# The first block of a gated cross-attention kernel: K projected before Q, four outputs at a time, the context loaded ahead of x

## The chip, the cores and the metric

The kernel runs on one core of a Trainium2 chip. The metric is the device time of one execution in microseconds (us). Five engines work beside each other and meet only at semaphores: TensorE (PE, with its weight loads shown as PEld), VectorE (DVE), ScalarE (ACT), GpSimd (POOL) and SyncE (SP), which here only issues transfers. All transfers of the part looked at here are issued by SP, in program order, and each issue stands behind the waits of the ones before it.

## The reference, cut to what matters

```python
x = x + tanh(g_xattn) * attention(layernorm(x), ctx, ctx)      # x, ctx: 4096 tokens x 1024
#   Q = layernorm(x) @ Wq.T + bq ; K = ctx @ Wk.T + bk ; V = ctx @ Wv.T + bv
#   for each token: score[h, g] = Q[h] . K[g] over the 16 heads of that token,
#   softmax over g, attn[h] = sum_g weight[h, g] * V[g], then @ Wo.T + bo
x = x + tanh(g_ffn) * moe(layernorm(x))                          # 64 experts, top 6, capacity 512
```

The attention is over the 16 heads of one token, so a block of tokens needs nothing of another block. All weights are the same for every block.

## The kernel before

The program has three phases: attention, routing with the output projection, and the experts. The change touches the first phase alone, and of it the first of 16 blocks.

**Tiles.** A block is 256 tokens. Every matrix product is done in three products of 16 bit halves: a number is split into a high and a low half (hi and lo), and hi*hi, hi*lo and lo*hi are summed. So each operand has to be split before PE can use it: ACT makes the high half by a copy, DVE or POOL subtracts it to make the low one. Weights come in as 24 pieces of 128 rows x 1024 (512 KB each; 8 of Wq, 8 of Wk, 8 of Wv) into a staging buffer `late` of four pieces. `split_w` on ACT makes the high half of a piece, `split_w` on DVE the low half, and only then may SP overwrite the staging place: piece m waits in `first()` of SP (line 334) until the low half of piece m-4 is made. The 24 pieces are loaded and split once, beside the first block.

**Block and units.** A block has 16 outputs of Q and K (128 channels x 256 tokens each, 8 of Q and 8 of K) and 4 outputs of V (128 tokens x 512 channels). An output of Q or K is 8 x 3 = 24 matmuls (`project`, lines 713 to 736), one of V is 24 matmuls that are twice as wide. The outputs go round four PSUM banks, `proj_ps0` to `proj_ps3`; a bank is free when ACT (even heads) and DVE (odd heads) have both copied it out with the bias (`keep`, lines 478 and 580). After that `split_qk` on ACT and DVE makes its halves. Every engine walks through a block in 24 chunks (`n`), and what stands in chunk n on an engine is fixed by the text of its `step`. In block 0 chunk n of ACT and DVE also holds `split_w(8 + n)`, ahead of `keep(n)`:

```python
for n in range(CHUNKS):
    if proj and not attend and n < 2 * KC:
        split_w(KC + n)
    if proj and n < QKC:
        keep(b, n)
```

**The input x.** A block of x (1 MB) is loaded, its mean and variance are taken on DVE (`moment`, lines 562 to 568), the root on POOL (`deviation`), the norm on DVE (line 573), its high half on ACT (line 476) and its low half on DVE (line 578), both into `xw`. Then a transposing transfer turns the 128-token half into `xt` (`turn`, line 289). That is done for two halves t = 0, 1, which share `xw`: the second high half waits until the first transfer has read it. Within a block this is done for the next block, at the chunks that the lists `STATS`, `XHI`, `XLO` and `XTURN` name.

**The context.** `ctx_t` (already transposed in memory) is loaded by `load_ctx` (1 MB), split by ACT into `ct_hi` (line 459) and by POOL into `ct_lo` (line 406). K and V need both.

**Order.** Before block 0, `first()` on SP loads x, the small vectors, the weight pieces in the order Wq, Wk, Wv and, between them, issues the two transposes of x and the context. PE starts with the 8 outputs of Q, waiting piece by piece in its first output only; K waits for all of the pieces of Wk, V for all of Wv:

```python
if first and o == 0 and n > 0:
    pe.wait_ge(w_lo_made, n + KC)
```

From block 1 on, PE also does the scores and the weighted sums of the block before, between the outputs.

Of the kernel before, what the change touches and what calls it, by code (L numbers as in the profile page):

```python
# [94 lines left out]
XHI = [6, 11]  # L95
XLO = [7, 12]
XTURN = [8, 13]
WO_SPLIT = 10
STATS = [3, 4]
# [17 lines left out]
def freed(b, j):  # L117

    if j >= BANKS:
        return b.times(UNITS, j - BANKS + 1)  # L120
    last = max(i for i in range(UNITS) if i % BANKS == j)
    return b.times(UNITS, last + 1 - UNITS)


def attention_phase(nc, persistent, gains, wq_wo, x, ctx_t, w_qkv, b_qkv, b_v, w_o, v_dram, attn_dram):
    ident, gates, apart = persistent["ident"], persistent["gates"], persistent["apart"]
    with ExitStack() as ctx:
# [105 lines left out]

        stage_wo = [x_in[:, i] for i in range(2)] + [
# [21 lines left out]
        def part_of_qk(i, b, n):  # L256
            head = 2 * (n % KC)
            return qk[i][:, b.base % 2, n // KC, :, head:head + 2]
# [14 lines left out]
        with nc.Block() as block:  # L273
            @block.sync
            def _(sp):
# [7 lines left out]
                def turn(b, t):  # L283
# [3 lines left out]
                    sp.wait_ge(projected, b.times(UNITS, KC - UNITS))  # L287
                    sp.sem_inc(apart, 1)
                    sp.dma_start_transpose(xt[:, :, :, t * P:(t + 1) * P].rearrange("p w k t -> p (w k) t"),
                                           xw[:].rearrange("p w d -> p (w d)")).then_inc(x_turned[t], 16)  # L290
# [62 lines left out]
                def step(b, proj, attend, more):  # L353
# [9 lines left out]
                    for n in range(CHUNKS):  # L363
                        if proj and n >= QKC and ends(n):
                            store_v(b, unit(n) - QKC)
                        if more and n in XTURN:
                            turn(b.plus(1), XTURN.index(n))
# [9 lines left out]
            def _(pool):  # L377
# [51 lines left out]
                def first():  # L429
                    for t in range(2):  # L430
                        deviation(Step(0), t)

                def step(b, proj, attend, more):
# [4 lines left out]
                    if proj:  # L438
                        split_ctx(b)
                    for n in range(CHUNKS):  # L440
                        if more and n in STATS:
                            deviation(b.plus(1), STATS.index(n))
# [11 lines left out]
            def _(act):  # L454
# [6 lines left out]
                def split_w(m):  # L461
                    act.wait_ge(w_landed[m % 4], 16 * (m // 4 + 1))
                    act.activation(w_hi[m // KC][:, m % KC, :], stage_w[:, m % 4, :], ACT.Copy, scale=SCALE
# [8 lines left out]
                def split_x(b, t):  # L472
                    act.wait_ge(x_normed, b.times(2, t + 1))

                    act.wait_ge(x_turned[1 - t], b.times(16, 16 * t))
                    act.activation(xw[:, 0], x_in[:, t], ACT.Copy).then_inc(x_hi_made, 1)

                def keep(b, n):
# [4 lines left out]
                    for half in range(2):  # L483
                        last = act.activation(kept(n, half, 0),  # L484
                                              proj_ps[n % BANKS][0:HD, half * P:(half + 1) * P], ACT.Identity,
                                              bias=bias[0:HD, n:n + 1], scale=1.0 / SCALE)
# [30 lines left out]
                def first():  # L517

# [4 lines left out]
                    split_x(Step(0), 0)  # L523
                    for m in range(KC):
                        split_w(m)
                        if m == 4:
                            split_x(Step(0), 1)
                    act.wait_ge(bias_landed, 16)

                def step(b, proj, attend, more):  # L530
                    if proj:
                        split_ctx(b)
                    for n in range(CHUNKS):
                        if proj and not attend and n < 2 * KC:

                            split_w(KC + n)
# [15 lines left out]
                        if more and n in XHI:  # L552
                            split_x(b.plus(1), XHI.index(n))

# [3 lines left out]
            def _(dve):  # L558
# [17 lines left out]
                def split_x(b, t):  # L576
                    dve.wait_ge(x_hi_made, b.times(2, t + 1))
                    dve.tensor_tensor(xw[:, 1], x_in[:, t], xw[:, 0], ALU.subtract).then_inc(x_lo_made, 1)

                def keep(b, n):  # L580
# [4 lines left out]
                    for half in range(2):  # L585
                        last = dve.tensor_scalar(kept(n, half, 1),  # L586
                                                 proj_ps[n % BANKS][HD:P, half * P:(half + 1) * P],
                                                 1.0 / SCALE, bias[HD:P, n:n + 1], ALU.mult, ALU.add)
# [15 lines left out]
                def split_w(m):  # L604
                    dve.wait_ge(w_hi_made, m + 1)
                    dve.scalar_tensor_tensor(w_lo[m // KC][:, m % KC, :], stage_w[:, m % 4, :], SCALE,  # L606
# [1226 lines left out]
```

## Time and profile before

| | |
|---|---|
| time, median of three runs | 3173.38 us (3172.43, 3173.38, 3179.69) |
| time of the profiled execution | 3170.95 us |
| its span, first to last instruction | 3169.2 us |
| PE busy | 2986.0 us (94%) |
| DVE busy | 2214.7 us (70%) |
| ACT, POOL busy | 1346.0 us (42%), 1372.6 us (43%) |
| mean granted clock of PE | 0.977 of full |

How to read it: the engines are in order, so each row of a timeline starts when its engine is free and its waits are met; the bracket at its end says how long the engine had been idle and who released it. Times are counted from the start of the span. A matmul's shown duration overlaps the next one's, so the pace of PE is read from the distance between starts or between two releases. The granted clock is a share of full speed: 1.00 is 2.4 GHz, 0.50 is 1.2 GHz. In the page's 40 slices PE is busy 5 and 8 tenths of the first two and 9 tenths or more of nearly all others.

### The profile page before, as it was taken

What the parts mean: (1) busy time and instruction counts of PE and PEld (TensorE: products, weight loads), DVE (VectorE), ACT (ScalarE), POOL (GpSimd) and SP (SyncE); (2) the same over time, 40 slices, a digit from 0 to 9 for tenths busy, and PEclk for the clock granted to TensorE, in tenths of its full rate; (3) what the DMA queues carried; (4) which work ended last, traced back from release to release, by engine and by line L of the source; (5) the groups of instructions that cost most, each with busy time, mean ns of one, the idle gap of its engine ahead of it and who ended that gap; (6) DMA issues with size and microseconds to landing.
All of it is one profiled execution on the core that took longest, in us unless ns stands there. A gap on an engine that the chain in (4) does not pass through costs nothing. (4 is left out here: it accounts for less than half of the span.)

```text
span 3169.2 us, 62918 instructions
## 1 busy us (share of the span) xinstructions
PE 2986.0 (94%) x21248; PEld 1813.3 (57%) x21248; DVE 2214.7 (70%) x3818; ACT 1346.0 (42%) x2172; POOL 1372.6 (43%) x1316
## 2 busy tenths in 40 slices
PE   5899999999999994999999969999999999999996
PEld 4677777777777762444444425555555555555552
DVE  6677777777777776777777755666666666666663
ACT  4444444444444442111111105555555555555552
POOL 1222222222222212445555544666666666666663
PEclk9999999999999996999999989999999999999998
DMA  7333334333333335444444427999999999999996
GB/s 235 78 88 84 88 88 107 98 85 87 85 87 85 87 97 177 123 140 139 134 139 133 138 80 217 269 282 278 265 275 276 264 281 280 278 286 270 284 273 138
DMA packets 433545, 546.48 MB, mean 172 GB/s; under 512 B 230391, under 2 KB 328695, under 8 KB 433376
## 3 DMA queue, kind: packets, MB, share of 16 engines
q1 hardware_dynamic: 353504, 309.12, 32.0%
q0 software_dynamic: 79872, 235.06, 31.7%
q8 instruction: 112, 1.84, 0.2%
q14 instruction: 57, 0.47, 0.1%
HBM read 340.27 MB, written 203.88 MB: 172 GB/s over the span
## 5 line engine op out<-in xcount | busy, mean ns | idle before, releaser
L1559 POOL DMA_INDIRECT out<-outs,target x256 | 402.3, 1572 | 296.2 <-ACT outs L1636 237.0
L1657 DVE TENSOR_TENSOR ext_lo<-eturn_ps,ext_hi 128x1024 f16<-128x1024 f32 x254 | 311.1, 1225 | 266.3 <-ACT ext_hi L1606 258.6
L1530 POOL DMA_INDIRECT rows<-rows_dram,index x256 | 355.2, 1388 | 120.7 <-POOL index L1526 59.4
L1606 ACT ACTIVATE ext_hi<-eturn_ps 128x1024 f16<-128x1024 f32 x254 | 260.1, 1024 | 220.6 <-PE eturn_ps L1720 164.1
L733 PE MATMUL proj_ps<-xt,wq_wo_hi 128*128 128x256 f16 x1024 | 280.5, 274 | 28.0 <-DMA xt<-xw 27.3
L1720 PE MATMUL eturn_ps<-ident,rows 128*128 128x128 f32 x2032 | 268.4, 275 | 28.5 <-DMA rows<-rows_dram,index 24.4
L733 PE MATMUL proj_ps<-ct_hi,wk_wv_hi 128*128 128x256 f16 x1024 | 280.2, 274 | 8.0 <-issue 8.0
L734 PE MATMUL proj_ps<-xt,wq_wo_hi 128*128 128x256 f16 x1024 | 280.3, 274 | 1.1 <-issue 1.1
L1720 PEld LDWEIGHTS eturn_ps<-ident,rows 128*128 128x128 f32 x2032 | 224.5, 141 | 97.6 <-DVE ext_lo L1657 50.1
L735 PE MATMUL proj_ps<-xt,wq_wo_lo 128*128 128x256 f16 x1024 | 280.2, 274 | 0.0
L734 PE MATMUL proj_ps<-ct_lo,wk_wv_hi 128*128 128x256 f16 x1024 | 280.0, 273 | 0.0
L735 PE MATMUL proj_ps<-ct_hi,wk_wv_lo 128*128 128x256 f16 x1024 | 280.0, 273 | 0.0
L1636 ACT ACTIVATE outs<-edown_ps,weight 128x512 f32<-128x512 f32 x256 | 176.0, 687 | 235.6 <-PE edown_ps L1745 222.8
L1702 DVE TENSOR_SCALAR outs<-edown_ps,weight 128x512 f32<-128x512 f32 x256 | 192.1, 751 | 115.3 <-PE edown_ps L1745 103.9
L484 ACT ACTIVATE whole<-proj_ps,bias 64x128 f32<-64x128 f32 x512 | 183.8, 359 | 187.8 <-PE proj_ps L735 183.3
L417 POOL TENSOR_TENSOR sc<-sc,neg_max 128x256 f32<-128x256 f32 x64 | 45.0, 703 | 449.0 <-DVE neg_max L626 449.0
L1081 POOL DMA_INDIRECT table_dram<-record,entry x192 | 204.2, 1063 | 76.3 <-issue 51.9
L586 DVE TENSOR_SCALAR whole<-proj_ps,bias 64x128 f32<-64x128 f32 x512 | 182.3, 356 | 69.3 <-PE proj_ps L735 57.2
L1651 DVE SCALAR_TENSOR_TENSOR ew_lo<-ew_in,ew_hi 128x2048 f16<-128x2048 f32 (+1 forms) x128 | 223.8, 1748 | 0.3 <-ACT ew_hi L1593 0.3
L749 PE MATMUL proj_ps<-wk_wv_hi,ct_hi 128*128 128x512 f16 x512 | 195.7, 382 | 12.0 <-DVE wk_wv_lo L606 12.0
L1319 PE MATMUL o_ps<-wq_wo_hi,at_hi 128*128 128x512 f16 x512 | 195.1, 381 | 11.8 <-DVE at_lo L1173 10.4
L1743 PE MATMUL edown_ps<-ew_hi,h_hi 128*128 128x512 f16 x512 | 194.7, 380 | 4.3 <-ACT outs L1636 4.3
(179 smaller groups left out, 7307.5 us busy)
## 6 DMA issues: line engine op xcount, KB each, us to landing
ew_in<-w_up SPq DMA_DIRECT2D x64, 1024.0 KB
ew_in<-w_down SPq DMA_DIRECT2D x64, 512.0 KB
x_in<-x SPq DMA_DIRECT2D x16, 1024.0 KB, 5.7
c_in<-ctx_t SPq DMA_DIRECT2D x16, 1024.0 KB, 7.9
v_dram<-vt SPq DMA_DIRECT2D x64, 256.0 KB, 2.0
late<-v_dram SPq DMA_DIRECT2D x32, 512.0 KB, 8.3
attn_dram<-attn SPq DMA_DIRECT2D x64, 256.0 KB, 2.0
a_in<-attn_dram SPq DMA_DIRECT2D x32, 512.0 KB, 4.0
```

Of the source, the lines that this page charges most:

```text
L733: pe.matmul(out, wh, hi[:, k, :], start=(k == 0), stop=False)
L734: pe.matmul(out, wh, lo[:, k, :], start=False, stop=False)
L735: last = pe.matmul(out, wl, hi[:, k, :], start=False, stop=(k == KC - 1))
L749: pe.matmul(proj_ps[j % BANKS][:], ch, wh, start=(k == 0), stop=False)
L1081: pool.indirect_dma_start(out=table_dram, out_offset=bass.IndirectOffsetOnAxis(ap=entry[:, par, k:k + 1], axis=0), in_=record[:, par, k, : ...
L1319: pe.matmul(to, stationary(0, c), moving(0, c), start=(c == 0), stop=False)
L1530: pool.indirect_dma_start(out=rows[:, par * TPE + k, :], out_offset=None, in_=rows_dram, in_offset=bass.IndirectOffsetOnAxis(ap=index[:, p ...
L1559: pool.indirect_dma_start(out=out, out_offset=bass.IndirectOffsetOnAxis(ap=target[:, k:k + 1], axis=0), in_=outs[:, k, :], in_offset=None, ...
L1606: act.activation(xt_hi[:, e.base % 2, :, k * P:(k + 1) * P], turned_ps(e, k), ACT.Copy).then_inc(xt_hi_made, 1)
L1651: dve.scalar_tensor_tensor(w_lo[w], w_in[w], SCALE, w_hi[w], ALU.mult, ALU.subtract).then_inc(w_lo_made[part], 1)
L1657: dve.tensor_tensor(xt_lo[:, e.base % 2, :, cols], turned_ps(e, k), xt_hi[:, e.base % 2, :, cols], ALU.subtract).then_inc(xt_lo_made, 1)
L1720: last = pe.transpose(turned_ps(e, k)[:, c, :], rows[:, par * TPE + k, c * P:(c + 1) * P], ident[:])
```

## The change

Block 0 alone is done differently; from block 1 on every engine runs the instructions of before.

- The weight pieces are loaded and split in the order Wk, Wq, Wv, and block 0 projects K, then Q, then V (`unit_at` maps a position in block 0 to the output it makes).
- The context is the first transfer, then two pieces, then x, then the other pieces. The context is split by ACT and POOL ahead of everything else.
- The first four outputs of K, and later the first four of Q, are made together: for each piece k PE does the three products of all four outputs (`project_as_weights_come`), so the four banks have to be free at once, and the four outputs are complete together. The other four outputs of each are made one after the other as before.
- Ten pieces rather than eight are split before the chunks begin, and chunk n of block 0 holds piece 10 + n, up to chunk 13.
- The preparation of x of block 0 is spread between the splits of the pieces, and its second half is written to `vt` (free until V); ACT's wait for the first transpose is gone there.
- The preparation of x of block 1 is moved to later chunks of block 0 (the table `X_AT_FIRST`), behind the last of the pieces. The transposes of block 1 are issued in SP's chunks 17 and 21, among the stores of V, and wait for the first 16 outputs of block 0 rather than the first 8.

```diff
+X_AT = {"stats": (3, 4), "norm": (5, 6), "hi": (6, 11), "lo": (7, 12), "turn": (8, 13)}
+X_AT_FIRST = {"stats": (11, 12), "norm": (13, 14), "hi": (15, 19), "lo": (16, 20), "turn": (17, 21)}
+EARLY_W = 10
...
+def opening(b):
+    return b.register is None and b.base == 0
+def unit_at(b, n):
+    return (n + KC) % QKC if opening(b) and n < QKC else n
...
+        def xw_of(b, t):
+            if opening(b) and t == 1:
+                return vt[:].rearrange("p u k w d -> p (u k w d)").rearrange("p (w d) -> p w d", w=2)
+            return xw[:]
...
# SP: turn
-                    sp.wait_ge(projected, b.times(UNITS, KC - UNITS))
+                    sp.wait_ge(projected, QKC if b.register is None and b.base == 1 else b.times(UNITS, KC - UNITS))
# SP: first
-                    load_x(Step(0))
-                    sp.dma_start(gates[:, 2:4], gains.to_broadcast([P, 2])).then_inc(gains_landed, 16)
-                    sp.dma_start(bias[:], b_qkv).then_inc(bias_landed, 16)
-                    sp.dma_start(bias_v[:], b_v.to_broadcast([P, D])).then_inc(bias_v_landed, 16)
+                    load_ctx(Step(0))
                     for m in range(CHUNKS):
 
                         sp.wait_ge(w_lo_made, max(m - 3, 0))
-                        sp.dma_start(stage_w[:, m % 4, :], w_qkv[m * P:(m + 1) * P, :]).then_inc(w_landed[m % 4], 16)
+                        c = unit_at(Step(0), m)
+                        sp.dma_start(stage_w[:, m % 4, :], w_qkv[c * P:(c + 1) * P, :]).then_inc(w_landed[m % 4], 16)
+                        if m == 1:
+                            load_x(Step(0))
                         if m == 3:
+                            sp.dma_start(bias[:], b_qkv).then_inc(bias_landed, 16)
+                            sp.dma_start(gates[:, 2:4], gains.to_broadcast([P, 2])).then_inc(gains_landed, 16)
+                        if m == KC - 1:
+                            sp.dma_start(bias_v[:], b_v.to_broadcast([P, D])).then_inc(bias_v_landed, 16)
+                        if m == KC + 2:
                             turn(Step(0), 0)
-                        if m == KC - 1:
+                        if m == KC + 3:
                             turn(Step(0), 1)
-                            load_ctx(Step(0))
-                        if m == CHUNKS // 2:
+                        if m == QKC:
                             load_x(Step(1))
...
# ACT: first (DVE's splits the same ten pieces, moment at m = 1, 2, norm at 3, 4, split_x at 5, 7)
+                    split_ctx(Step(0))
+                    for m in range(EARLY_W):
+                        split_w(m)
+                        if m in (5, 7):
+                            split_x(Step(0), (m - 5) // 2)
...
# ACT and DVE: step
-                        if proj and not attend and n < 2 * KC:
-                            split_w(KC + n)
+                        if opening(b) and n < CHUNKS - EARLY_W:
+                            split_w(EARLY_W + n)
...
# PE
+                def project_as_weights_come(b, n):
+
+                    input_ready(b, n)
+                    for i in range(BANKS):
+                        freed_bank(b, n + i)
+                    for k in range(KC):
+                        pe.wait_ge(w_lo_made, n + k + 1)
+                        for i in range(BANKS):
+                            products(b, n + i, k)
...
-                        if proj and n < QKC:
+                        if opening(b) and n % KC == 0 and n < QKC:
+                            project_as_weights_come(b, n)
+                        elif opening(b) and n % KC < BANKS and n < QKC:
+                            continue
+                        elif proj and n < QKC:
                             project(b, n)
```

PE at its second group of outputs. Before, its program after seven of the eight pieces of the first output (bank 0) runs into the second output (bank 1):

```order
L733 MATMUL proj_ps0<-xt,wq_wo_hi 128x256 [waits w_lo_made]
L734 MATMUL proj_ps0<-xt,wq_wo_hi 128x256
L735 MATMUL proj_ps0<-xt,wq_wo_lo 128x256
L733 MATMUL proj_ps1<-xt,wq_wo_hi 128x256 [waits odd_kept,even_kept]
L734 MATMUL proj_ps1<-xt,wq_wo_hi 128x256
L735 MATMUL proj_ps1<-xt,wq_wo_lo 128x256
L733 MATMUL proj_ps1<-xt,wq_wo_hi 128x256
```

After the change, at the border of the first and the second piece (line 757 is what was 733, `ct_hi` and `ct_lo` are the context's halves):

```order
L757 MATMUL proj_ps3<-ct_hi,wk_wv_hi 128x256
L758 MATMUL proj_ps3<-ct_lo,wk_wv_hi 128x256
L759 MATMUL proj_ps3<-ct_hi,wk_wv_lo 128x256
L757 MATMUL proj_ps0<-ct_hi,wk_wv_hi 128x256 [waits w_lo_made]
L758 MATMUL proj_ps0<-ct_lo,wk_wv_hi 128x256
L759 MATMUL proj_ps0<-ct_hi,wk_wv_lo 128x256
L757 MATMUL proj_ps1<-ct_hi,wk_wv_hi 128x256
```

The wait for a weight piece stands ahead of every twelve matmuls, and the bank changes every three matmuls; before it changed every 24.

DVE from its start. Before (the 562 and 568 rows are the statistics of x, 573 the norm, 578 the low half of x, 606 the low half of a weight piece, 675 the mask):

```order
L562 BN_STATS stats<-x_in 128x6 x2
L568 BN_AGGR moments<-stats 128x2
L562 BN_STATS stats<-x_in 128x6 x2
L568 BN_AGGR moments<-stats 128x2
L573 TENSOR_SCALAR x_in<-x_in,moments,rstd 128x1024 x2
L578 TENSOR_TENSOR xw<-x_in,xw 128x1024
L606 SCALAR_TENSOR_TENSOR wq_wo_lo<-late,wq_wo_hi 128x1024 x5
L578 TENSOR_TENSOR xw<-x_in,xw 128x1024
L606 SCALAR_TENSOR_TENSOR wq_wo_lo<-late,wq_wo_hi 128x1024 x3
L675 TENSOR_REDUCE mask<-sc_t 128x32
```

After (594, 600, 605, 610 and 641 are the same in this order):

```order
L641 SCALAR_TENSOR_TENSOR wk_wv_lo<-late,wk_wv_hi 128x1024 x2
L594 BN_STATS stats<-x_in 128x6 x2
L600 BN_AGGR moments<-stats 128x2
L641 SCALAR_TENSOR_TENSOR wk_wv_lo<-late,wk_wv_hi 128x1024
L594 BN_STATS stats<-x_in 128x6 x2
L600 BN_AGGR moments<-stats 128x2
L641 SCALAR_TENSOR_TENSOR wk_wv_lo<-late,wk_wv_hi 128x1024
L605 TENSOR_SCALAR x_in<-x_in,moments,rstd 128x1024
L641 SCALAR_TENSOR_TENSOR wk_wv_lo<-late,wk_wv_hi 128x1024
L605 TENSOR_SCALAR x_in<-x_in,moments,rstd 128x1024
L641 SCALAR_TENSOR_TENSOR wk_wv_lo<-late,wk_wv_hi 128x1024
L610 TENSOR_TENSOR xw<-x_in,xw 128x1024
```

The first two pieces now stand ahead of the statistics of x, and each further part of x's preparation stands between two pieces.

## Rows read from the trace of the kernel before

**Rows 1.** The page: busy us (share of the span) and instructions of each engine.

```profile
PE 2986.0 (94%) x21248; PEld 1813.3 (57%) x21248; DVE 2214.7 (70%) x3818; ACT 1346.0 (42%) x2172; POOL 1372.6 (43%) x1316
```

**Rows 2.** Waits of PE, 0 to 200 us (who waited, for whom: us, times, longest).

```profile
PE proj_ps L733 <- DMA xt<-xw: 27.3, 1, 27.3
PE proj_ps L749 <- DVE wk_wv_lo L606: 12.0, 1, 12.0
PE proj_ps L733 <- issue: 8.0, 1, 8.0
PE attn_ps L785 <- DVE late L648: 1.7, 1, 1.7
```

**Rows 3.** Timeline of PE (start us, us, engine, line, operation, tiles) [idle before].

```profile
93.94 0.61 PE L749 MATMUL proj_ps<-wk_wv_hi,ct_hi 128*128 128x512 f16 x1 [12.04 <-DVE wk_wv_lo L606]
...
115.96 0.38 PE L751 MATMUL proj_ps<-wk_wv_hi,ct_lo 128*128 128x512 f16 x1
116.18 0.27 PE L733 MATMUL proj_ps<-xt,wq_wo_hi 128*128 128x256 f16 x1
```

**Rows 4.** Busy time by 2 us (PE, PEld, DVE, ACT, POOL), granted clock, DMA share, GB/s.

```profile
54.00:56.00 2.00, 0.00 (x0) 0.00 (x0) 1.97 (x3) 1.48 (x2) 0.00 (x0) 1.00 0.62 242
56.00:58.00 2.00, 0.00 (x0) 0.00 (x0) 1.95 (x5) 1.96 (x5) 0.00 (x0) 0.52 0.51 145
...
62.00:64.00 2.00, 2.00 (x16) 1.62 (x15) 0.57 (x3) 0.39 (x2) 0.00 (x0) 0.78 0.29 51
```

**Rows 5.** Timeline of SP.

```profile
0.89 0.46 SPq L280 DMA_DIRECT2D x_in<-x  x1
```

**Rows 6.** Time to landing of the tile c_in, 0 to 130 us.

```profile
DMA to landing us min/median/max: 6.5/6.5/9.0
```

**Rows 7.** Timeline of ACT.

```profile
31.25 1.91 ACT L459 ACTIVATE ct_hi<-c_in 128x2048 f16<-128x2048 f32 x1 [7.23 <-DMA c_in<-ctx_t]
...
66.22 0.74 ACT L484 ACTIVATE whole<-proj_ps,bias 64x128 f32<-64x128 f32 x2 [0.44 <-PE proj_ps L735]
...
68.84 0.74 ACT L484 ACTIVATE whole<-proj_ps,bias 64x128 f32<-64x128 f32 x2 [0.44 <-PE proj_ps L735]
...
101.56 0.63 ACT L494 ACTIVATE vt<-whole_v 128x512 f16<-128x512 f32 x1 [6.35 <-DVE whole_v L595]
```

**Rows 8.** Timeline of POOL.

```profile
33.23 4.08 POOL L406 TENSOR_TENSOR ct_lo<-c_in,ct_hi 128x2048 f16<-128x2048 f32 x1 [22.54 <-ACT ct_hi L459]
...
102.37 1.16 POOL L411 TENSOR_TENSOR vt<-whole_v,vt 128x512 f16<-128x512 f32 x1 [48.99 <-ACT vt L494]
```

**Rows 9.** Timeline of DVE.

```profile
12.60 4.62 DVE L606 SCALAR_TENSOR_TENSOR wq_wo_lo<-late,wq_wo_hi 128x1024 f16<-128x1024 f32 x4
...
34.20 4.18 DVE L606 SCALAR_TENSOR_TENSOR wk_wv_lo<-late,wk_wv_hi 128x1024 f16<-128x1024 f32 x1 [7.94 <-ACT wk_wv_hi L463]
...
100.84 0.69 DVE L595 SCALAR_TENSOR_TENSOR whole_v<-proj_ps,bias_v 128x512 f32<-128x512 f32 x1 [5.40 <-PE proj_ps L751]
```

**Rows 10.** Groups of DVE, 0 to 116 us (count | busy us, mean ns | idle before).

```profile
L586 DVE TENSOR_SCALAR whole<-proj_ps,bias 64x128 f32<-64x128 f32 x32 | 11.4, 356 | 2.1 <-PE proj_ps L735 1.4
L606 DVE SCALAR_TENSOR_TENSOR wq_wo_lo<-late,wq_wo_hi 128x1024 f16<-128x1024 f32 x8 | 9.3, 1220 | 3.0 <-ACT wq_wo_hi L463 3.0
L601 DVE TENSOR_TENSOR qk_lo<-whole,qk_hi 128x256 f16<-128x256 f32 x16 | 6.7, 427 | 0.4
L562 DVE BATCH_NORM_STATS2 stats<-x_in 128x6 f32<-128x512 f32 x8 | 5.1, 676 | 6.0 <-DMA x_in<-x 6.0
L578 DVE TENSOR_TENSOR xw<-x_in,xw 128x1024 f16<-128x1024 f32 x4 | 4.9, 1217 | 0.0
L573 DVE TENSOR_SCALAR x_in<-x_in,moments,rstd 128x1024 f32<-128x1024 f32 x4 | 3.2, 797 | 0.9 <-POOL rstd L402 0.9
```

**Rows 11.** Time to landing of the tile late (the weight pieces), 0 to 95 us.

```profile
DMA to landing us min/median/max: 3.3/4.8/10.0
```

**Rows 12.** Time to landing of line 289 (the transposes), 0 to 420 us.

```profile
DMA to landing us min/median/max: 4.2/4.3/9.0
```

More of the change, by code:

```diff
@@ L365, in step @@
                             store_v(b, unit(n) - QKC)
-                        if more and n in XTURN:
-                            turn(b.plus(1), XTURN.index(n))
+                        if more:
+                            for t in tile_at(b, "turn", n):
+                                turn(b.plus(1), t)
                         if attend:
@@ L437, in step @@
                         pool.memset(late[:, 2:4], 0.0).then_inc(probs_zeroed, 1)
-                    if proj:
+                    if proj and not opening(b):
                         split_ctx(b)
                     for n in range(CHUNKS):
-                        if more and n in STATS:
-                            deviation(b.plus(1), STATS.index(n))
+                        if more:
+                            for t in tile_at(b, "stats", n):
+                                deviation(b.plus(1), t)
                         if attend:
@@ L522, in first @@
                     act.activation(gates[:, 2:4], gates[:, 0:2], ACT.Copy, scale=1.0 / SCALE).then_inc(tanh_made, 1)
[L523 to L527, printed above, removed]
                     act.wait_ge(bias_landed, 16)
                 def step(b, proj, attend, more):
-                    if proj:
+                    if proj and not opening(b):
                         split_ctx(b)
                     for n in range(CHUNKS):
-                        if proj and not attend and n < 2 * KC:
-                            split_w(KC + n)
+                        if opening(b) and n < CHUNKS - EARLY_W:
+                            split_w(EARLY_W + n)
                         if proj and n < QKC:
@@ L551, in step @@
                                 exps(b.plus(-1), i)
-                        if more and n in XHI:
-                            split_x(b.plus(1), XHI.index(n))
+                        if more:
+                            for t in tile_at(b, "hi", n):
+                                split_x(b.plus(1), t)
                 steps(act, first, step)
@@ L712, in _, with freed_bank, products @@
             def _(pe):
-                def project(b, n):
-                    part, o = n // KC, n % KC
-                    if n == 0:
+                def freed_bank(b, n):
+                    pe.wait_ge(even_kept, freed(b, n))
+                    pe.wait_ge(odd_kept, freed(b, n))
+                def products(b, n, k):
+                    part, o = unit_at(b, n) // KC, n % KC
+                    hi, lo = (xt[:, 0], xt[:, 1]) if part == 0 else (ct_hi, ct_lo)
+                    out = proj_ps[n % BANKS][:, 0:BLK]
+                    wh, wl = (w[part][:, k, o * P:(o + 1) * P] for w in (w_hi, w_lo))
+                    pe.matmul(out, wh, hi[:, k, :], start=(k == 0), stop=False)
+                    pe.matmul(out, wh, lo[:, k, :], start=False, stop=False)
+                    last = pe.matmul(out, wl, hi[:, k, :], start=False, stop=(k == KC - 1))
+                    if k == KC - 1:
+                        last.then_inc(projected, 1)
@@ L724, in project @@
-                    pe.wait_ge(even_kept, freed(b, n))
-                    pe.wait_ge(odd_kept, freed(b, n))
-                    hi, lo = (xt[:, 0], xt[:, 1]) if part == 0 else (ct_hi, ct_lo)
-                    out = proj_ps[n % BANKS][:, 0:BLK]
-                    for k in range(KC):
-                        if first and n == 0:
-                            pe.wait_ge(w_lo_made, k + 1)
-                        wh, wl = (w[part][:, k, o * P:(o + 1) * P] for w in (w_hi, w_lo))
-                        pe.matmul(out, wh, hi[:, k, :], start=(k == 0), stop=False)
-                        pe.matmul(out, wh, lo[:, k, :], start=False, stop=False)
-                        last = pe.matmul(out, wl, hi[:, k, :], start=False, stop=(k == KC - 1))
```

78 lines of the change are left out of this document (43 added, 35 removed).

## The prediction

> **What bounds the kernel now.** I read the page first: PE is busy 94% of the span [rows 1], so a change that reorders one block can only win from PE's idle time or lose by adding to it. The waits of PE say where that idle time is in the first 200 us: 27.3 us before its first matmul (a transpose of x), 8.0 us ahead of the first K output (named "issue", but the wait there is for the pieces of Wk), 12.0 us ahead of the first V output (the last piece of Wv), and 1.7 us in block 1, where the weighted sum waits for DVE [rows 2]. The first three lie in block 0. The timeline of PE gives the ends: V starts at 93.94, its last matmul starts at 115.96, block 1 starts at 116.18 [rows 3]. From there the blocks are bound by PE, so what block 0 gains or loses moves all that follows. The table by slices shows a second cost: after the gap that ends at 58.79 the granted clock is 0.52 in 56 to 58 and in 62 to 64 it is 0.78, that is low (1.2 GHz) until about 62.9, though it was still 1.00 in 54 to 56, when PE had already stopped [rows 4]. 4.1 us of PE's work at half speed cost 2.1 us.
>
> So I work out one number: when can PE start block 1, against 116.2?
>
> **Step 1, the first product.** c_in is issued where x was, at 0.89 [rows 5], and its shortest landing in the trace is 6.5 us [rows 6]: 7.4. ACT splits it in 1.91 us [rows 7], POOL follows in 4.08 us, and from the start of the one to the end of the other it is 6.06 us (31.25 to 37.31) [rows 7, 8]: 13.5. DVE's first piece is not beside this but behind it: at 34.20 the same DVE operation took 4.18 instead of 1.22 us and ended 1.07 us after POOL [rows 8 to 10]. So the first piece is split, and PE starts, at 14.5, not 27.3.
>
> **Step 2, DVE to the first half of K.** From here DVE is the slowest, since it takes on the preparation of x and the pieces. By its groups [rows 10]: nine more pieces of 1.22 us (11.0), two statistics of two rows of 0.68 and a small one behind them, 1.55 each (3.1), two norms of 0.8 (1.6), two low halves of 1.22 (2.4), and 0.4 taken for the mask: 18.5, so 33.0. A piece's round trip, 4.8 us to land (3.3 to 10.0) [rows 11], about 1 on ACT (half of the context's 1.91) and 1.2 on DVE, is covered by the four staging places, at one piece in 1.9 to 2.4 us. PE does its 12 matmuls for a piece in 1.3 us (an output of 24 takes 2.62, the distance of two releases [rows 7]), 2.6 at the low clock, and follows the pieces either way, to about 30. The transposes of x are issued at about 28 and 31 and land by 36: hidden, Q starts later. Then DVE's chunks: a piece and two bank copies 1.93 us in chunks 0 and 1, with the low half of an output (0.43) 2.36 from chunk 2 [rows 10]. Bank 0 is free at 34.9, banks 0 to 3 take PE's outputs 4 to 7 from there to 45.4, and DVE's copy of output 7 ends at 51.1 (33.0, two chunks of 1.93, six of 2.36 less the last 0.43, and 0.6 for the pieces whose landing stands behind the transposes).
>
> **Step 3, Q.** Its first four outputs need all four banks, so PE idles from 45.4 to 51.1. I count the low clock for their start, as after the gap of [rows 4]. 4 x 2.62 = 10.5 us, and 2.1: 63.7. They come complete together, so DVE waits until 62.7 and is then behind: copy and low half of the first (1.1), four chunks of 2.36 (9.4), two statistics of the next x (3.1) and the last piece (1.2): 77.6. PE is done with Q at 74.2.
>
> **Step 4, V and the next x.** V starts at 77.6 instead of 93.94 and takes 4 x 5.17 (100.84 to 116.34, three outputs [rows 3, 9]): 98.3. But the next x is now prepared behind the weights. DVE reaches the first low half at 84.3 (two norms, three bank copies, four low halves of outputs), then V's first tile; DVE, ACT and POOL take 2.7 us for a tile of V (100.84 to 103.53) [rows 7 to 9], and SP stores it before it issues the first transpose, at 87.4. Landing takes 4.3 us (4.2 to 9.0) [rows 12]: 91.7. High and low half of the second, 2.3, to 94.1; the third tile of V 2.7, to 96.8; its store 0.4; the second transpose lands at 101.5. So PE waits about 3 us at the start of block 1, where before it waited for nothing. The wait of 1.7 us in block 1 goes: it hangs on POOL, which works off the end of V, and that lies 3 us earlier against block 1.
>
> **The sum.** 116.2 - 101.5 = 14.7, and 1.7: 16.4 us. All other edits (the order of the biases, the gates, the waits that are moved) stand beside waiting engines and cost nothing; were they to delay DVE, each us would count once. The profiled execution took 3170.95 us (1.8 more than its span, which stays), so 3154.6; the median of the three runs is 2.4 higher, so I forecast 3157.
>
> Bounds of what no row shows: c_in as the first transfer, 6.5 to 9.0 us, so 0 to 2.5 later, and as nothing is in front of it now it may be 1 less than 6.5 (an estimate); I take 6.5. The clock: no gap lowers it (2.1 better) or all on the path do (4.2 worse). The transposes: 4.3 to 9.0, twice 4.7 worse; I take 4.3, as the 9 us of before stood behind a context load, which now lies long before. The landing of the pieces: 3.3 to 10.0; 10.0 for one of them in the stretch to 33 would cost some 3 us, as the four places cover 7. PE's change of bank every three matmuls: block 1's first matmul goes to another bank than the one before it and starts 0.22 us behind it [rows 3], the pace of V's wide ones, so I take nothing for it.
>
> **Rivals.**
> (a) Every gap lowers the clock. PE's work in block 0 now comes in bursts: gaps of about 5, 6, 3.5 and 3 us (ahead of K's second half, Q, V, block 1). The trace speaks against it for the short ones: in 54 to 56 PE was idle and the clock still at 1.00 [rows 4]. Price: 2.1 for V and 2.1 for block 1 (the one ahead of K's second half is hidden by DVE): 3161. The Trainium skill ("TensorE: Matmul & The Clock Gate", section "Why this matters for your kernels") speaks against the change here: it asks to keep bursts of matmuls free of longer idle gaps between them, as after one the clock is back at its low level. If all of these gaps count, it is 3161 by that rule; by the slices 3157.
> (b) The pieces keep their pace. Before, 24 pieces were split from 12.60 to 93.94, 3.4 us each [rows 3, 9]. If the loads set that, not the queue behind x's transposes, the last piece comes at 13.5 + 81 = 95, block 1 starts 23.8 later (as from 77.6 to 101.5), at 118.8, and with the 1.7 it is 3174: no change. Against it: a round trip of 7 us over four places gives 1.8 us a piece.
> (c) The transposes of block 1 land as slowly as the slowest of before, 9.0 us [rows 12]: 9.4 us more, 3166. For it: each stands right behind a store of V; against it: 4.2 to 4.3 in the other blocks.
> (d) Slower: the clock stays low through block 0 because of its bursts, from K's second half on. Then outputs take 5.24: K's half to 55.9, Q from 56.6 in eight outputs to 98.6, V 41.4 more to 140. Block 1 starts 24 us late, less 1.7: 3196. It decides from about 33 us of such work on. Against it: after 58.79 the clock came back within 4.1 us of work [rows 4], and the runs of four outputs last 10 us.
>
> **How the numbers follow.** Forecast 0.68 (own range 3151 to 3163), (a) 0.12, (b) 0.07, (c) 0.08, (d) 0.05. A measurement here tells about 0.3% (9.5 us) from no change. Faster than 3163.9: nearly all of the forecast (0.66), two thirds of (a) (0.08), a quarter of (c) (0.02): 0.76, and 0.02 for cases in between; same 0.16: (b), the rest of (a) and (c) and the forecast's edge; slower 0.06, (d) and a little of (b). The range that holds 8 in 10 takes in (a) and most of (c) and leaves out (b) and (d): 3149 to 3168.
>
> **What would show it.** PE's first matmul at 14 to 16 us, of the context; a first DVE piece of about 4 us beside POOL's; the first four outputs of Q starting near 51 with the low clock; V starting at 75 to 80; a wait of 2 to 5 us for the transpose at the start of block 1, which begins at 98 to 104; no wait for the weighted sum there. Wrong it would be if the wait for V stays near 94 (b), if the wait ahead of block 1 is over 8 us (c), or if the clock is low in 80 to 100 (a, d).

## The result, and the profile after

The changed kernel takes 3161.41 us (median of six runs, 3159.85 to 3162.19), the kernel before on the same chip 3172.9 us (six runs). The ratio is 0.9961, with an interval of 0.9948 to 0.9974, which lies below 1: faster, by some 11 us here and by 9 against the 3170.5 of the kernel before beside the experiments. The forecast was 3157, with a range of 3149 to 3168.

The profiled execution has a span of 3160.4 us, 8.8 less than before (3169.2). Nearly all of it lies in block 0. Timeline of PE after the change, the rows in which block 0's parts start (columns as in [rows 3]):

```profile
13.78 0.37 PE L757 MATMUL proj_ps<-ct_hi,wk_wv_hi 128*128 128x256 f16 x1 [13.78 <-DVE wk_wv_lo L641]
...
34.22 0.37 PE L757 MATMUL proj_ps<-ct_hi,wk_wv_hi 128*128 128x256 f16 x1 [5.27 <-DVE whole L619]
...
55.16 0.37 PE L757 MATMUL proj_ps<-xt,wq_wo_hi 128*128 128x256 f16 x1 [6.46 <-DVE whole L619]
...
82.31 0.61 PE L797 MATMUL proj_ps<-wk_wv_hi,ct_hi 128*128 128x512 f16 x1 [3.60 <-DVE wk_wv_lo L641]
...
107.50 0.27 PE L757 MATMUL proj_ps<-xt,wq_wo_hi 128*128 128x256 f16 x1 [2.72 <-issue]
```

The rows are, in turn, the first product of K, K's second half, Q, V and block 1. Against [rows 3] block 1 starts at 107.50 instead of 116.18: 8.7 us, where 14.7 were forecast. PE starts 13.5 us earlier than before (13.78 against 27.3 in [rows 2]) and then meets four gaps: 5.27, 6.46, 3.60 and 2.72. The last is named "issue", but the first matmul of block 1 reads `xt`, and the second transpose has just landed there. Waits of PE, 0 to 200 us, against [rows 2]:

```profile
PE proj_ps L757 <- DVE wk_wv_lo L641: 15.9, 5, 13.8
PE proj_ps L757 <- DVE whole L619: 14.2, 5, 6.5
PE proj_ps L797 <- DVE wk_wv_lo L641: 3.6, 1, 3.6
PE proj_ps L757 <- issue: 2.7, 1, 2.7
PE attn_ps L833 <- DVE late L683: 1.3, 1, 1.3
```

The first four rows lie in block 0 and are 36.4 us, where the three of [rows 2] are 47.3: 10.9 less, where block 1 starts 8.7 earlier, so that PE takes 2.2 longer between its gaps. The clock is little of that: the matmuls start at half pace (0.21 us apart instead of 0.11, in V 0.43 instead of 0.22) for 11.1 us of block 0 before, in three stretches, and for 11.7 after, in four. Most of it is the eleven gaps (the four and seven short ones) in place of two: at each, some 0.16 us go beside the idle time of the row, as the last matmul ahead of it is shown with 0.27 us where else the next starts after 0.11. The second row is new: 14.2 us in which PE waits for DVE to copy out banks. The last is the wait of the weighted sum in block 1, 1.3 where it was 1.7; it was forecast to go. The clock, by slices of 2 us (columns as in [rows 4]):

```profile
50.00:52.00 2.00, 0.00 (x0) 0.00 (x0) 1.94 (x4) 1.74 (x5) 0.00 (x0) 0.86 0.82 211
...
56.00:58.00 2.00, 2.00 (x11) 1.45 (x10) 0.50 (x1) 0.00 (x0) 0.00 (x0) 0.50 0.86 268
...
80.00:82.00 2.00, 0.00 (x0) 0.00 (x0) 1.83 (x4) 0.41 (x2) 0.64 (x1) 1.00 0.00 0
82.00:84.00 2.00, 1.69 (x5) 0.59 (x6) 1.92 (x5) 0.88 (x3) 0.89 (x2) 0.54 0.00 0
...
106.00:108.00 2.00, 0.50 (x5) 0.48 (x6) 0.00 (x0) 1.98 (x2) 1.64 (x2) 1.00 0.44 82
```

It is at its low level (0.50, 1.2 GHz) while Q starts, as forecast, and also while V starts after a gap of 3.60, which was not. At the start of block 1, after 2.72, it stays at 1.00. The kernel before started V at the low level too:

```profile
94.00:96.00 2.00, 2.00 (x5) 0.67 (x6) 1.39 (x4) 0.48 (x1) 0.00 (x0) 0.50 0.00 0
```

### The profile page after: what moved, and what is told of

Same layout as the page of the kernel before. It is cut to its first block and busy times, and to the rows that moved or that the text cites. A ratio compares the mean times of both kernels' runs of the same rounds, so it can differ in the third digit from the quotient of the medians.

```text
span 3160.4 us, 62916 instructions
## 1 busy us (share of the span) xinstructions
PE 2989.5 (95%) x21248; PEld 1813.4 (57%) x21248; DVE 2214.6 (70%) x3818; ACT 1345.9 (43%) x2172; POOL 1370.7 (43%) x1316
## 5 line engine op out<-in xcount | busy, mean ns | idle before, releaser
L757 PE MATMUL proj_ps<-xt,wq_wo_hi 128*128 128x256 f16 x1024 | 280.1, 274 | 11.1 <-DVE whole L619 7.2
L1754 DVE TENSOR_SCALAR outs<-edown_ps,weight 128x512 f32<-128x512 f32 x256 | 192.1, 751 | 115.0 <-PE edown_ps L1797 104.5
L1645 ACT ACTIVATE ew_hi<-ew_in 128x2048 f16<-128x2048 f32 (+1 forms) x128 | 188.9, 1476 | 24.4 <-DMA ew_in<-w_up 24.4
```

The costliest lines, as they stand in the source:

```text
L757: pe.matmul(out, wh, hi[:, k, :], start=(k == 0), stop=False)
```

## The experiments

Theory: the group of four outputs of Q sets the end of block 0. It needs four free banks at once, so PE waits for DVE; its outputs come complete together, so DVE then waits for PE; and the last pieces of Wv, which stand behind those copies on DVE, come late, so V waits. Rivals: the low clock after the gaps takes what is missing; the transposes of x hold up the weight loads behind them; or the order of the products matters little and the gain comes from moving x of block 1 alone. The kernel before took 3170.66 us beside experiments 1 to 4 and 3170.45 beside 5 to 7. What follows the start of block 1 takes 3050.2 to 3053.5 us in the nine profiles, so places in block 0 are read from the traces and the totals from the ratios.

**1. Q one output after the other, K's group kept.**

```diff
                     for k in range(KC):
+                        if opening(b) and n % KC == 0:
+                            pe.wait_ge(w_lo_made, n + k + 1)
                         products(b, n, k)
...
-                        if opening(b) and n % KC == 0 and n < QKC:
+                        if opening(b) and n == 0:
                             project_as_weights_come(b, n)
-                        elif opening(b) and n % KC < BANKS and n < QKC:
+                        elif opening(b) and n < BANKS:
                             continue
```

> K's first four outputs stay together, Q's eight outputs are made one after the other, the first of them piece by piece. Theory one (the group of four holds both sides up: PE waits until 54.9 for the fourth bank, then DVE waits from 56.5 to 66.3 for the first output of the four, so the last pieces come late): PE starts Q near 49.5, as soon as DVE has made the sixteenth piece; DVE no longer waits; the last piece is ready near 71 instead of 82.3; no low clock at the start of V, as PE works until about 70.5; block 1 starts at 95 to 97 instead of 107.5. Time 10 to 12 us under the changed kernel, near 3150. Rival (the pieces come as fast as SP and the transfers bring them, the group of four only fills the wait): the last piece stays at 80 or later, block 1 at 105 or later, time within 3 us of the changed kernel.

Measured: 3150.02 us (3148.37 to 3151.56), ratio 0.9935 (0.9918 to 0.9951). PE's timeline:

```profile
70.65 0.39 PE L799 MATMUL proj_ps<-wk_wv_hi,ct_hi 128*128 128x512 f16 x1 [1.73 <-DVE wk_wv_lo L641]
...
95.12 0.37 PE L757 MATMUL proj_ps<-xt,wq_wo_hi 128*128 128x256 f16 x1 [3.57 <-issue]
```

V starts 11.7 us earlier (70.65 against 82.31) and block 1 12.4 us earlier. The 11.7 can be read from the rows: the gap of 6.46 ahead of Q, 2.4 more in Q itself (23.28 us from its first matmul to its last against 20.85; a further gap of 0.69, and most of the rest the low clock), 1.87 more of waiting ahead of V (3.60 less 1.73), and K's second half 0.75 later (34.22 against 33.47): 11.5. The last is not the work of Q's group: up to there the two programs are the same, and in experiment 3 too it starts at 33.40. So Q's group costs some 11.6 of the 12.4, and differences of under 1 us between the starts of two profiles say little. DVE's part shows in these rows of the changed kernel's timeline:

```profile
54.18 0.73 DVE L619 TENSOR_SCALAR whole<-proj_ps,bias 64x128 f32<-64x128 f32 x2
...
66.35 0.73 DVE L619 TENSOR_SCALAR whole<-proj_ps,bias 64x128 f32<-64x128 f32 x2 [9.85 <-PE proj_ps L759]
...
81.08 1.17 DVE L641 SCALAR_TENSOR_TENSOR wk_wv_lo<-late,wk_wv_hi 128x1024 f16<-128x1024 f32 x1
```

First PE waits for DVE's copy at 54.18, then DVE waits 9.85 us for the four outputs, and the last piece is split at 81.08. With Q in turn the same split stands at 69.42. The group makes the two engines take turns. The theory holds. Block 1 now starts behind a gap of 3.57 us and at the low clock, which the start alone does not show.

**2. Neither group: K and Q both one output after the other.**

```diff
                     for k in range(KC):
+                        if opening(b) and n % KC == 0:
+                            pe.wait_ge(w_lo_made, n + k + 1)
                         products(b, n, k)
...
-                        if opening(b) and n % KC == 0 and n < QKC:
-                            project_as_weights_come(b, n)
-                        elif opening(b) and n % KC < BANKS and n < QKC:
-                            continue
-                        elif proj and n < QKC:
+                        if proj and n < QKC:
                             project(b, n)
```

> No outputs are made together: K and Q are made one after the other, the first of each piece by piece. Everything else is as in the changed kernel. Theory one (in K's first half DVE's copies set the pace, which wait for pieces 10 to 12, so PE's order there is of no account): block 1 starts within 1 us of where it starts with Q alone in turn (95 to 97), and PE works without the gap from 29 to 34, so the clock stays high there. Rival (K's group of four is what the gain comes from, since it lets PE work while the pieces arrive): three outputs of 2.6 us come after the eighth piece, block 1 starts 6 to 8 us later than with Q alone in turn, at 102 to 104.

Measured: 3150.24 us, ratio 0.9941 (0.9924 to 0.9957). Block 1 starts at 95.69, 0.6 later than with K's group, and the two times are the same within their intervals. So the group for K, where PE really does follow the pieces as they come, is worth nothing to the time: what PE does earlier there it waits for afterwards (4.71 us ahead of K's second half in experiment 1).

**3. The gaps ahead of Q and V filled with matmuls into an unused bank.**

```diff
+                    if n > 0:
+                        fill(56)
                     for i in range(BANKS):
                         freed_bank(b, n + i)
...
+                        fill(32)
                         pe.wait_ge(w_lo_made, CHUNKS)
```

> The changed kernel with 56 matmuls of 256 columns into an unused bank ahead of the wait for Q's four banks (6.1 us at the fast pace) and 32 ahead of the wait for the last piece of Wv (3.5 us). Their results are not used. Theory (the clock fell in both gaps, 6.5 and 3.6 us, and costs 1.7 us at Q and 2.0 us at V): the granted clock stays 1.00 from 44 to 107, Q's first four take 10.5 us, V 20.7, block 1 starts at 103.5 to 104.5, 3 to 4 us earlier. Rival (the low clock at V is hidden by the chain of the next x, which then sets block 1): V is 2 us shorter but the wait ahead of block 1 grows by as much; block 1 at 105 to 106.

Measured: 3157.68 us, ratio 0.9962 (0.9948 to 0.9976). PE's timeline and the slices:

```profile
80.02 0.39 PE L805 MATMUL proj_ps<-wk_wv_hi,ct_hi 128*128 128x512 f16 x1
...
104.43 0.37 PE L757 MATMUL proj_ps<-xt,wq_wo_hi 128*128 128x256 f16 x1 [3.52 <-issue]
```

```profile
56.00:58.00 2.00, 2.00 (x21) 1.80 (x19) 0.00 (x0) 0.00 (x0) 0.00 (x0) 1.00 0.76 217
82.00:84.00 2.00, 2.00 (x11) 0.94 (x10) 1.92 (x5) 1.25 (x3) 0.00 (x0) 1.00 0.00 0
...
104.00:106.00 2.00, 1.57 (x8) 1.16 (x9) 0.00 (x0) 0.11 (x1) 2.00 (x2) 0.56 0.74 164
```

Q and V now run at 1.00, and block 1 starts 3.1 us earlier than after the change. V itself takes 20.9 us (80.02 to 104.43, less the wait of 3.52) instead of 22.5 (82.31 to 107.50, less 2.72): the low clock at V cost 1.6. But half of that goes into the wait for the transpose, and after 3.52 us of it block 1 starts at the low clock. Q's start was already 0.8 us earlier than after the change (54.35 against 55.16), as K's second half was; in Q itself 1.5 us are gained (21.79 from its first matmul to its last against 23.28). So of the 3.1 us the clock explains some 2.3, not 12. The ratio is that of the change within its interval, the profiled span 4.4 us less (3156.0).

**4. Block 0's two transposes replaced by plain copies of the same bytes.** Block 0's Q is then of an x that is not transposed.

```diff
+                    if opening(b):
+                        sp.dma_start(xt[:].rearrange("p w k t -> p (w k t)")[:, t * 2 * D:(t + 1) * 2 * D],
+                                     xw_of(b, t).rearrange("p w d -> p (w d)")).then_inc(x_turned[t], 16)
+                        return
```

> Block 0's two transposing transfers of x are replaced by plain copies of the same 512 KB each, with 4 KB rows, so Q of block 0 gets x untransposed. Theory (pieces 10 to 12 are late because their transfers stand behind the two transposes, whose issue holds SP for 4.0 and 3.3 us and whose transfers hold the engines): DVE's waits for pieces 10 to 12, 5.8 us together, fall under 2 us, DVE's copy of output 7 ends at 50 to 51.5 instead of 54.9, Q starts there and block 1 starts at 103 to 104.5. Rival (the four staging places and the round trip set the pace there): DVE still waits 4 us or more, Q starts at 54 or later, and block 1 stays within 1 us of 107.5.

Measured: 3158.34 us, ratio 0.9963 (0.995 to 0.9975); Q starts at 52.27 and block 1 at 104.59. Timeline of SP after the change, and below it the same stretch with plain copies (the first number after the start is how long the issue held SP):

```profile
26.63 4.03 SPq L311 DMA_TRANSPOSE xt<-xw  x1
30.71 1.60 SPq L355 DMA_DIRECT2D late<-w_qkv  x1
32.49 3.29 SPq L311 DMA_TRANSPOSE xt<-vt  x1
```

```profile
26.52 0.56 SPq L312 DMA_DIRECT2D xt<-xw  x1
27.14 0.56 SPq L359 DMA_DIRECT2D late<-w_qkv  x1
28.41 0.47 SPq L312 DMA_DIRECT2D xt<-vt  x1
```

Waits of DVE from 14 to 84 us, the row of Wq's pieces, after the change and with plain copies:

```profile
DVE wq_wo_lo L641 <- ACT wq_wo_hi L493: 6.0, 4, 2.7
```

```profile
DVE wq_wo_lo L645 <- ACT wq_wo_hi L497: 2.8, 3, 1.8
```

The transposes hold SP for 7.3 us in place of 1.0. With plain copies the two loads of Wq behind them are issued 3.6 and 6.4 us earlier (27.14 and 29.41 against 30.71 and 35.83), but ACT can split those pieces only 1.6 and 3.4 us earlier (34.09 and 36.65 against 35.70 and 40.08), so the hold of SP does not pass on in full. DVE still waits 2.8 us (under 2 was expected), Q starts 2.9 us earlier, at 52.27 (50 to 51.5 expected), and block 1 as much (104.59, just outside 103 to 104.5). So the transposes do delay the weights, and that is worth some 3 us; the rest of the waits is there without them.

**5. Experiment 2 with the transposes of block 1 one chunk earlier**, ahead of the stores of V that they stood behind.

```diff
-X_AT_FIRST = {..., "hi": (15, 19), "lo": (16, 20), "turn": (17, 21)}
+X_AT_FIRST = {..., "hi": (15, 19), "lo": (16, 20), "turn": (16, 20)}
```

> As with no outputs made together, and the two transposes of block 1's x are issued in SP's chunks 16 and 20, ahead of the first and the third store of V, instead of 17 and 21 behind them. Theory (with Q in turn, PE's wait of 3.5 us ahead of block 1 and the low clock after it come from SP standing in a store of V until POOL has split the tile, while x is long ready): the first transpose is issued when DVE has made the low half, near 77.5 instead of 81.2, the second near 85 instead of 91.2 and lands by 90; no wait ahead of block 1, which starts when V ends, at 91.5 to 92.5 instead of 95.7, and the clock stays at 1.00 there. Time 4 to 6 us under that of the version without the early transposes (3150.2): 3144 to 3146. Rival (the transposes land later among the stores, or the stores they delay hold up the tiles of V): block 1 at 94 or later, time within 2 us of 3150.

Measured: 3144.26 us (3143.08 to 3146.46), ratio 0.9918 (0.9905 to 0.9932), faster than both kernels. Timeline of SP after the change, then here (a row of two spans the wait between them); and PE's here:

```profile
92.66 2.02 SPq L311 DMA_TRANSPOSE xt<-xw  x1
97.31 5.50 SPq L328 DMA_DIRECT2D v_dram<-vt  x2
103.00 1.45 SPq L311 DMA_TRANSPOSE xt<-xw  x1
```

```profile
76.93 1.97 SPq L311 DMA_TRANSPOSE xt<-xw  x1
79.65 4.35 SPq L328 DMA_DIRECT2D v_dram<-vt  x2
84.76 2.93 SPq L311 DMA_TRANSPOSE xt<-xw  x1
```

```profile
90.97 0.27 PE L757 MATMUL proj_ps<-xt,wq_wo_hi 128*128 128x256 f16 x1
...
124.19 0.86 PE L835 MATMUL attn_ps<-late 128*64 128x128 f16 x24 [1.68 <-DVE late L683]
```

The transpose now lands before V ends, and block 1 starts without a wait and at the full clock. PE's matmuls keep full pace from 32.4 on; up to there they run at half pace. Of the span's 26.7 us (3169.2 to 3142.5) 25.2 are the earlier start of block 1 (116.18 less 90.97). The wait of the weighted sum is back at its 1.7.

**6. The kernel before with nothing but x of block 1 moved behind the pieces** (the table `X_AT_FIRST`; order Q, K, V, x first, no groups).

```diff
-XHI = [6, 11]
-XLO = [7, 12]
-XTURN = [8, 13]
-STATS = [3, 4]
+X_AT = {"stats": (3, 4), "norm": (5, 6), "hi": (6, 11), "lo": (7, 12), "turn": (8, 13)}
+X_AT_FIRST = {"stats": (11, 12), "norm": (13, 14), "hi": (15, 19), "lo": (16, 20), "turn": (17, 21)}
...
```

Where the engines' steps read the lists, they now read `X_AT_FIRST` in block 0 and `X_AT`, with the old places, in the others.

> The kernel before with one thing of the change alone: the preparation of block 1's x stands in the later chunks of block 0 (the table of the change; the transposes in SP's chunks 17 and 21). Q first, x loaded first, eight pieces early, no outputs together. Theory (the kernel before lost its time because x of block 1 stood between the pieces on DVE and ACT, and ACT waited 9.7 us for its first transpose; so most of the gain needs neither the new order nor the groups): K starts at 54 to 55 instead of 58.8, V at 76 to 79 instead of 93.9, and block 1, set by x's second transpose, at 100 to 103 instead of 116.2, thus 4 to 7 us earlier than in the changed kernel (107.5). Time 3155 to 3159. Rival (the gain comes from the context and K at the front): V stays at 85 or later, block 1 at 108 or later, time over 3162.

Measured: 3159.99 us, ratio 0.9964 (0.9951 to 0.9978). PE's timeline, and two slices at the first gap:

```profile
53.91 0.27 PE L740 MATMUL proj_ps<-ct_hi,wk_wv_hi 128*128 128x256 f16 x1 [3.80 <-issue]
...
81.05 0.61 PE L756 MATMUL proj_ps<-wk_wv_hi,ct_hi 128*128 128x512 f16 x1 [4.35 <-DVE wk_wv_lo L612]
...
106.81 0.27 PE L740 MATMUL proj_ps<-xt,wq_wo_hi 128*128 128x256 f16 x1 [2.67 <-issue]
```

```profile
52.00:54.00 2.00, 0.09 (x1) 0.12 (x2) 1.94 (x4) 1.43 (x3) 0.00 (x0) 1.00 0.75 190
54.00:56.00 2.00, 2.00 (x14) 1.53 (x14) 1.96 (x4) 0.00 (x0) 0.00 (x0) 0.71 0.77 254
```

K starts where expected, V and block 1 later than expected (V's start is again at the low clock). Yet this one table starts block 1 at 106.81, 9.4 us earlier than before and no later than the whole change does.

**7. Experiment 6 with the transposes one chunk earlier**, as in 5.

```diff
-X_AT_FIRST = {..., "turn": (17, 21)}
+X_AT_FIRST = {..., "turn": (16, 20)}
```

> The kernel before with the late preparation of block 1's x and its transposes in SP's chunks 16 and 20. Theory: block 1 starts when V ends, at 97 to 100, 2 to 4 us earlier than with chunks 17 and 21; time 3152 to 3156. What is then left between this and the version with the context and K first, no outputs together and early transposes (92) is what the new order is worth: 6 to 8 us. Rival (the order is worth nothing, since DVE's pieces and copies set V's start in either): the two are within 2 us.

Measured: 3158.01 us, ratio 0.9962 (0.9949 to 0.9975).

```profile
103.54 0.27 PE L740 MATMUL proj_ps<-xt,wq_wo_hi 128*128 128x256 f16 x1
```

Block 1 starts at 103.54 (97 to 100 expected), after V at 81.12 as in experiment 6. Between this kernel and experiment 5 lies the rest of the change without its groups: the context first, K ahead of Q, ten pieces instead of eight ahead of the chunks, and block 0's x spread between the pieces with its second half in `vt`. Together they are worth 12.6 us (103.54 to 90.97), where 6 to 8 were expected of the order; which of them brings how much was not tried.

**Together**, by the start of block 1 (us), with what the profiled spans gained beside it. Each worth holds for this order of the steps. Block 1 itself starts at the low clock in 1 and 2, which only the spans count:

| step | from | to | worth | of the span |
|---|---|---|---|---|
| x of block 1 behind the pieces (before to 6) | 116.18 | 106.81 | 9.4 | 9.8 |
| its transposes a chunk earlier (6 to 7) | 106.81 | 103.54 | 3.3 | 3.0 |
| context first, K, Q, V, ten early pieces, block 0's x spread (7 to 5) | 103.54 | 90.97 | 12.6 | 13.9 |
| the transposes late again (5 to 2) | 90.97 | 95.69 | -4.7 | -4.3 |
| K's group of four (2 to 1) | 95.69 | 95.12 | 0.6 | -1.8 |
| Q's group of four (1 to the change) | 95.12 | 107.50 | -12.4 | -11.8 |

The sum, unrounded, is the change's 8.7. Its gain is as large as that of moving the next block's x; the new opening without groups is worth 12 us more, and Q's group gives them back.

## Why the prediction was right or wrong

**Step 1** held: the first product at 13.78 (14.5 forecast). The context was split earlier than forecast, as POOL's row shows, and DVE's first piece was held behind POOL:

```profile
8.50 4.06 POOL L433 TENSOR_TENSOR ct_lo<-c_in,ct_hi 128x2048 f16<-128x2048 f32 x1 [5.79 <-ACT ct_hi L488]
```

```profile
9.39 5.38 DVE L641 SCALAR_TENSOR_TENSOR wk_wv_lo<-late,wk_wv_hi 128x1024 f16<-128x1024 f32 x2 [9.39 <-ACT wk_wv_hi L493]
```

Two pieces take 5.38 us, 4.2 and 1.2. The Trainium skill ("SBUF — State Buffer", "Who interferes with whom") says that a DVE operation with two SBUF inputs and a GpSimd operation that reads SBUF hold a common port in turn, the later one standing still for all of the earlier; the 4.2 agrees: the piece starts 0.9 us after POOL's row and ends 1.1 after its end, where a piece by itself takes 1.2.

**Step 2** is where most of the loss lies. Up to the first copies of K DVE was a little ahead of it: ten pieces and x were done at 31.4 (33.0 forecast), and bank 0 was free at 34.1 (34.9). The term that failed is the next: it took the pieces' round trip as covered by the four staging places and had 0.6 us for pieces that come late behind the transposes. DVE after the change:

```profile
32.08 1.22 DVE L641 SCALAR_TENSOR_TENSOR wq_wo_lo<-late,wq_wo_hi 128x1024 f16<-128x1024 f32 x1 [0.68 <-ACT wq_wo_hi L493]
33.34 0.73 DVE L619 TENSOR_SCALAR whole<-proj_ps,bias 64x128 f32<-64x128 f32 x2
...
36.79 1.23 DVE L641 SCALAR_TENSOR_TENSOR wq_wo_lo<-late,wq_wo_hi 128x1024 f16<-128x1024 f32 x1 [2.72 <-ACT wq_wo_hi L493]
...
41.16 1.23 DVE L641 SCALAR_TENSOR_TENSOR wq_wo_lo<-late,wq_wo_hi 128x1024 f16<-128x1024 f32 x1 [2.39 <-ACT wq_wo_hi L493]
```

0.68, 2.72 and 2.39 are 5.8. The prediction counted the transposes' landing as hidden and not the time for which their issue holds SP, 4.03 and 3.29 us, with the loads of the next pieces queued behind. With plain copies DVE's waits for these pieces fall from 6.0 to 2.8 us (experiment 4), so the transposes are about half of it. That the other half is the pieces' round trip through four staging places was only argued. Q started at 55.16, 4.1 us later than forecast.

**Step 3** had the right mechanism: PE waits for the four banks, then DVE for the four outputs, and the low clock at Q's start is there. From Q's start to V's it forecast 26.5 us; it was 27.2. What it did not ask is what the same stretch would take with Q in turn. It priced the group's costs without counting them as the change's largest loss: experiment 1 puts it at 11.6 to 12.4. The low clock at Q's start cost 1.5 (experiment 3) rather than 2.1.

**Step 4** forecast 23.9 us from V's start to block 1; it was 25.2. V took 22.5 rather than 20.7, 1.6 of it the low clock (experiment 3), and the wait for the transpose was 2.72 rather than 3.2. The 20.7 was V at full clock throughout, which the kernel before did not show: there V took 22.2 (93.94 to 116.18). Late transposes as the bound of block 1's start were right, and with Q in turn they were worth more than their wait: experiment 5 takes 4.7 us by moving them.

**The sum.** 4.06 from step 2, 0.65 from step 3 and 1.29 from step 4 are the 6.0 that block 1 starts later than forecast. The wait of the weighted sum was to fall by 1.7 and fell by 0.4. The step that failed is that it hangs on the end of V: in the kernel before the same wait stands in the blocks behind, far from V of block 0. Waits of PE, 200 to 500 us, before:

```profile
PE attn_ps L785 <- DVE late L648: 5.5, 4, 1.5
```

That is one wait of 1.3 to 1.5 us a block. In block 1 it is 1.3 in the six kernels in which PE waits for x's transpose ahead of block 1, and 1.7 in the other three (before, 5 and 7): only 0.4 hung on block 0's end. What the rest hangs on was not tried.

That the time came out only 4.4 us above the forecast is in part luck. The profiled execution was forecast at 3154.6 and took 3162.11, 7.5 more; the forecast then added 2.4 for the median of the kernel before, and the changed kernel's median lies 0.7 below its profiled execution.

**Rival (a)** named the right time, 3161, but by luck and only in part for its reason. Of its two gaps the one ahead of V lowered the clock (1.6, not 2.1) and the one ahead of block 1 did not. A low clock in 80 to 100 was to show the forecast wrong, and it was low from 82 to about 85.6. Its argument against itself was misread: that the clock is still 1.00 in a slice in which PE idles [rows 4] does not show that the gap is harmless. In experiment 6 the slice 52 to 54 is idle at 1.00, and the clock falls in the next one, with PE at work again. The gaps of 3.52, 3.54, 3.57, 3.60 and 3.80 us in these runs each had a stretch at the low clock beside or right behind them; those of 2.67 and 2.72 had none. The rule of the Trainium skill that the prediction cites ("TensorE: Matmul & The Clock Gate", section "Why this matters for your kernels") agrees with that. Of the others, (b) fell with V at 82.31, though the pieces' loads did hold DVE up, (c) with a landing of 4.4 us for the transposes of block 1, (d) with slices of 1.00 between the gaps.

**What stays open.** In experiment 5 DVE still waits 4.6 us for the pieces of Wq; what block 1 would gain without these waits was not tried. Why V in experiments 6 and 7 starts at 81 rather than 76 to 79 was not tried apart.

## What to carry to other kernels

Making several outputs together as their weights come was worth nothing here for K and cost some 12 us for Q: where the engine that empties the banks is the slower one, as DVE here, the two engines wait for each other in turn. So price such a group against the same outputs made one by one. A change of several parts is worth taking apart: here one table gave as much as the whole, and the part worth most was hidden by another that cost as much. Ask what an issue that holds its queue does to the loads queued behind it, and look after each saved wait for the next transfer that is late, here the next block's transpose.

## What was not expected of the hardware

A transposing transfer held SP's queue for 4.03 and 3.29 us while weight loads were under way and for 2.02 and 1.45 among the stores of V; a plain copy of the same bytes held it for 0.56 and 0.47. In the kernel before the first two transposes held it for 1.43 and 1.79, also between weight loads; what sets the time was not tried. The granted clock can fall after the gap that lowers it, with PE already back at work: in experiment 2 block 1 starts after a gap of 3.54 us at full pace and drops in the next slice.

```profile
95.69 0.27 PE L757 MATMUL proj_ps<-xt,wq_wo_hi 128*128 128x256 f16 x1 [3.54 <-issue]
95.79 0.27 PE L758 MATMUL proj_ps<-xt,wq_wo_hi 128*128 128x256 f16 x1
```

```profile
94.00:96.00 2.00, 0.32 (x3) 0.32 (x4) 0.00 (x0) 1.34 (x1) 2.00 (x2) 1.00 0.65 131
96.00:98.00 2.00, 2.00 (x12) 1.42 (x10) 0.00 (x0) 0.00 (x0) 2.00 (x2) 0.50 0.99 244
```

The column of the granted clock reads 1.00 from the start of a span, also where PE's first matmuls run at half pace. After the change, in the slice 14 to 16, 11 matmuls stand, where at full pace (60 to 62) there are 21:

```profile
14.00:16.00 2.00, 2.00 (x11) 1.40 (x10) 1.97 (x3) 1.06 (x1) 0.00 (x0) 1.00 0.62 170
```

For the first stretch of work the distance of the starts tells the pace, and not this column.
